# Three late loads of an outer-product kernel move from ScalarE's DMA queue to SyncE's

### What is the reference?

```python
x = inputs.reshape(-1, F, D)                    # (2048, 32, 64)
xt = jnp.transpose(x, (0, 2, 1))
had = jnp.einsum('bhd,bmd->bhmd', xt, xt).reshape(B, F, D, D)
iu, ju = jnp.triu_indices(D, k=1)
y = had[:, :, iu, ju].reshape(B, -1)            # (2048, 32 * 2016)
```

### Which lines change?

The table of loads names, for each of the three late ones, the group before whose store it is issued: 9, 21 and 29. SyncE issues them at these places of its own queue, behind waits for the tiles that held the slots, and ScalarE's loop no longer issues any. The first four loads stay at the head of ScalarE's program.

```diff
-LOADS = ((0, 1), (1, 4), (4, 7), (7, 10), (10, 11), (11, 14), (14, 16))
+LOADS = ((0, 1, None), (1, 4, None), (4, 7, None), (7, 10, None), (10, 11, 9), (11, 14, 21), (14, 16, 29))
...
+        def load(queue, n):
+            t0, t1, _ = LOADS[n]
+            at = slot_of(t0) * STRIDE
+            queue.dma_start(even_odd[:, at:at + (t1 - t0) * STRIDE],
+                            x_tiles[:, t0 * STRIDE:t1 * STRIDE]).then_inc(x_loaded[n], 16)
...
         @block.scalar
...
-            for n, (t0, _) in enumerate(LOADS):
-                if t0 < SLOTS:
-                    load(n)
+            for n, (_, _, before) in enumerate(LOADS):
+                if before is None:
+                    load(act, n)
...
                 double(t)
-                for n, (t0, t1) in enumerate(LOADS):
-                    if t0 >= SLOTS and t1 - 1 - SLOTS == t - DOUBLED:
-
-                        act.wait_ge(lower_computed, len(lower) * first_unit(t - DOUBLED + 1))
-                        load(n)
...
         @block.sync
...
                     c = first_unit(t) + n
+                    for u, (_, t1, before) in enumerate(LOADS):
+                        if c == before:
+
+                            sp.wait_ge(upper_computed, len(upper) * first_unit(t1 - SLOTS))
+                            sp.wait_ge(lower_computed, len(lower) * first_unit(t1 - SLOTS))
+                            load(sp, u)
                     sp.wait_ge(upper_computed, len(upper) * (c + 1))
                     sp.wait_ge(lower_computed, len(lower) * (c + 1))
                     store(t, fields, c % BUFFERS)
```

More of the change, by code:

```diff
@@ L67, in load_of @@
     def load_of(t):
-        return next(n for n, (t0, t1) in enumerate(LOADS) if t0 <= t < t1)
+        return next(n for n, (t0, t1, _) in enumerate(LOADS) if t0 <= t < t1)
     def slot_of(t):
```

### What did one profiled run look like?

How to read it: one execution, slowest core, us unless ns; L and a number is a source line. 1 busy time by engine, 2 the same in 40 slices (tenths; PEclk the granted TensorE clock), 3 DMA queues, 4 the chain that set the end, 5 groups by cost and what they waited for, 6 DMA issues and landing times.

```text
span 1269.0 us, 2462 instructions
## 1 busy us (share of the span) xinstructions
DVE 895.9 (71%) x1107; ACT 32.4 (3%) x34; POOL 731.3 (58%) x1110
## 2 busy tenths in 40 slices
DVE  5776866866577675776776776876866866866862
ACT  1000000000000000000000000000000000000000
POOL 5664655755466564665665664665665665655651
DMA  9999999999999999999999999999999999999998
GB/s 407 440 416 434 449 428 425 449 425 426 434 431 425 445 431 425 423 433 445 423 433 423 445 433 423 425 449 427 426 423 449 429 423 450 427 425 449 423 427 364
DMA packets 10387, 545.42 MB, mean 430 GB/s; under 512 B 1152, under 2 KB 1152, under 8 KB 1152
## 3 DMA queue, kind: packets, MB, share of 16 engines
q1 hardware_dynamic: 9360, 528.49, 96.4%
q10 hardware_dynamic: 1008, 16.78, 3.2%
HBM read 16.78 MB, written 528.48 MB: 430 GB/s over the span
## 4 chain that ended last, share of the span: by engine, by line
DMA 62%; DVE 36%; ACT 0%; issue 0%; DVEq 0%; ACTq 0%
DMA out_dram<-products 62%; DVE products L143 36%; DMA even_odd<-x_dram 0%; ACT even_twice L113 0%; ACT even_twice L114 0%; DVEq L77 0%; DVEq L152 0%; ACTq L125 0%
## 5 line engine op out<-in xcount | busy, mean ns | idle before, releaser
L143 DVE TENSOR_TENSOR products<-even_twice,even_odd 128x976 f32<-128x976 f32 (+18 forms) x1105 | 895.7, 887 | 347.7 <-DMA out_dram<-products 341.2
L168 POOL TENSOR_TENSOR products<-even_odd 128x112 f32<-128x112 f32 (+17 forms) x1105 | 731.0, 710 | 510.0 <-DMA out_dram<-products 505.4
L113 ACT COPY even_twice<-even_odd 128x992 f32<-128x992 f32 x16 | 15.8, 989 | 1058.4 <-DVE products L143 1051.9
L114 ACT COPY even_twice<-even_odd 128x1024 f32<-128x1024 f32 x16 | 16.1, 1009 | 0.0
L121 ACT ACT_TABLE_LOAD x1 | 1.3, 1283 | 2.7 <-issue 2.7
L146 DVE MEMSET even_twice<- 128x32 f32 x2 | 0.1, 85 | 0.8 <-PEq L214 0.8
L170 POOL MEMSET even_odd<- 128x8 f32 x1 | 0.1, 105 | 0.3 <-POOLq L214 0.3
L214 POOL MEMSET const-float32-0.0<- 128x1 f32 x1 | 0.1, 99 | 0.2 <-issue 0.2
L121 ACT COPY warm<-even_odd 128x8 f32<-128x8 f32 x1 | 0.2, 198 | 0.0
L214 POOL MEMSET const-bfloat16-1.0<- 128x1 bf16 x1 | 0.1, 102 | 0.0
L214 POOL MEMSET const-uint8-127<- 128x1 uint8 x1 | 0.1, 102 | 0.0
## 6 DMA issues: line engine op xcount, KB each, us to landing
out_dram<-products SPq DMA_DIRECT2D x63, 8064.0 KB, 24.1
even_odd<-x_dram ACTq DMA_DIRECT2D x4, 3072.0 KB, 27.8
out_dram<-products SPq DMA_DIRECT2D x1, 6048.0 KB, 25.1
even_odd<-x_dram ACTq DMA_DIRECT2D x2, 1024.0 KB, 15.3
even_odd<-x_dram ACTq DMA_DIRECT2D x1, 2048.0 KB, 29.5
out_dram<-products SPq DMA_DIRECT2D x1, 2016.0 KB, 16.4
```

The costliest lines, as they stand in the source:

```text
L113: nc.scalar.copy(twice[:, :, 0:D - 1], even[:, :, 1:D]).then_inc(even_doubled, 1)
L114: nc.scalar.copy(twice[:, :, D - 1:W], even).then_inc(even_doubled, 1)
L143: return nc.vector.tensor_tensor(place(buffer, k, i, m), first, second, MULT)
L168: return nc.gpsimd.tensor_tensor(place(buffer, k, i, m), first, second, MULT)
```

### How long did it take before?

| what | value |
|---|---|
| median of 3 runs | 1271.33 us (1271.22 to 1271.92) |
| the profiled execution, its span | 1270.88 us, 1269.0 us |
| VectorE, GpSimd, ScalarE busy | 71%, 58%, 3% |
| HBM read, written | 16.78 MB, 528.48 MB |
| chain that ended last | DMA out_dram<-products 62%, VectorE products 36% |
| issue of an 8064 KB store to its landing, median | 24.1 us |
| late loads (ScalarE's queue): 1024, 3072, 2048 KB, issued at | 80.8, 312.3, 473.8 us |

### What did the forecast say?

DMA engines were taken to bound the kernel; about half of some 4 us that the late loads cost above their bytes was to come back: 1271.3 - 2.0 = 1269.3 us, range 1266.8 to 1272.5.

### What happened to the run time?

Run time stayed within half a per cent, up by 0.13%.

The changed kernel took 1273.22 us (median of 22 runs, 1272.50 to 1273.73) against 1271.39 us (22 runs, 1270.69 to 1275.19) for the kernel before: a ratio of 1.0013, 95% interval 1.0007 to 1.0018. It is 1.8 us slower. The profiled execution took 1273.60 us, with a span of 1271.8 us.

What follows compares the result with a forecast made beforehand.

Steps and rivals of the forecast that it cites:

- DMA bounds the kernel, and no byte goes away: Wherever the change acts: DMA engines run at 435 GB/s, share 1.00; moving loads to another queue alone leaves the time.
- The new waits, the later places and VectorE's idle time cost nothing: SyncE's waits, loads about four groups later, and VectorE's added idle time were each to cost nothing; VectorE has 5 us spare.
- 4 us above their bytes: Periods around the three late loads: 18.4 us measured against 14.4 us of bytes, with two queues sharing each engine.
- One queue puts each load as a block between two stores: Loads in the stores' queue: no sharing with another queue, so about half of the 4 us comes back, 2.0 us.
- The rival: In one queue engines stop about 1 us at each of six store-load turns, nothing recovered: 1277 us; chance of slower 0.11.

### Why was the prediction wrong?

The main cause of the 1.8 us: the slowest of the 16 DMA engines sets the end of the kernel, and it pays 17.5 us for the three loads in the stores' queue where it paid 15.15 us while they were in ScalarE's queue. (This engine takes 2396 ns for a store packet that the others move in 2380; what a load costs it is the step that its landings make there.) In the stores' queue the packets of a load follow one another, and up to a third of them are slowed: they average 347, 1030 and 730 ns where they took 309, 913 and 611. Slowed packets alone don't settle the time, though. With all 6 MB as one block in ScalarE's queue an average engine lost 19.4 us, against 18.0 in the changed kernel and 16.4 before, but the slow engine paid 15.25 us, and the kernel took 1271.72 us, level with the kernel before.

- **DMA bounds the kernel, and no byte goes away: right.** The time moved by 0.13%, and everything that moved is in how long the engines take over the same bytes.
- **The new waits, the later places and VectorE's idle time cost nothing: right but for a little.** SyncE issued the 3 MB load 0.09 us after the store ahead of it. With the loads four groups earlier in SyncE's queue the kernel took 1272.49 us (1.0010, 1.0001 to 1.0019), so 0.7 of the 1.8 us came back with the place; that is what the slow engine saved on the 1 MB load (2.46 us instead of 3.17). Loads issued one tile later from ScalarE's queue took 1272.06 us in two clusters of runs, with an interval (0.9999 to 1.0016) that spans no change and most of the loss.
- **That the three loads cost 4 us above their bytes, because two queues share each engine: the step that failed.** The 4 us were read from the periods in which stores landed, and those follow whichever engine is last. The engine that sets the end paid 15.15 us for 14.46 us of bytes: 0.7 us of surplus, not 4. The rest fell on engines that had time to spare. Load packets between store packets ran at 309, 913 and 611 ns, their plain lengths; the sharing cost an average engine 1.7 us in longer store packets, and the slow engine little of that. There was no 4 us to get back half of.
- **"One queue puts each load as a block between two stores, as stores already follow one another at the full rate": the second half of the same step.** Loads don't follow stores as stores follow stores. The load packets ran at 347, 1030 and 730 ns, single ones up to 2.5 us; an engine spent 16.9 us on them instead of 14.7.
- **The rival, a stop of 1 us at each of six turns, 1277 us: right in kind and side, too large.** The loads cost 2.3 us more on the slow engine, 0.8 us each. Nor is it a price of the turn: 26 extra loads of 64 KB cost 0.18 us each from either queue. It takes loads of a size: six of 1 MB took 1276.88 us in SyncE's queue and 1272.10 us in ScalarE's; all 6 MB as one block in SyncE's queue took 1270.98 us.

That the slow engine's cost is the time shows in its sums. The last landing less the cost of the late loads on this engine, in the profiles in which it ends last or within 0.3 us of it:

| late loads | cost, us | last landing, us | difference, us |
|---|---|---|---|
| ScalarE's queue, three (before) | 15.15 | 1268.55 | 1253.4 |
| ScalarE's queue, one block | 15.25 | 1268.74 | 1253.5 |
| SyncE's queue, one block | 15.3 | 1268.54 | 1253.2 |
| SyncE's queue, one early, one of 5 MB | 15.7 | 1269.12 | 1253.4 |
| SyncE's queue, three, contiguous rows | 16.4 | 1269.95 | 1253.5 |
| SyncE's queue, three, earlier | 16.8 | 1270.19 | 1253.4 |
| SyncE's queue, three (the change), two profiles | 17.5, 17.5 | 1271.36, 1270.77 | 1253.9, 1253.3 |
| SyncE's queue, six | 22.4 | 1275.82 | 1253.4 |

What is left over stays within 0.7 us while the cost runs over 7 us. In ScalarE's queue three loads, six loads and one block all cost this engine between 14.4 and 15.3 us. With three late or six loads in that queue another engine lands last, by 2.0 and 1.4 us, so there the slow engine doesn't set the time, and those two profiles aren't in the table.

The Trainium skill, "DMA: Bandwidth & Descriptors", section "Issuing engines are not separate DMA queues", says that transfers from several engines run on the same 16 DMA engines and interleave, and that using several issuers saves only the time to issue. The first half agrees with the trace (eight load packets of an engine spread over 19.1 us, a store packet between each two). The second doesn't hold for reads behind writes here: for six loads of 1 MB the issuer's queue made 4.8 us.

Open: why read packets are slowed, and why the slow engine loses less when loads come from the other queue. Following one another isn't the whole reason, since the packets of a 5 MB load were slowed between store packets too. Rows 128 KB apart aren't the main reason (1025 ns a packet from contiguous memory, 1030 without). That an engine waits for reads from a memory busy with other engines' writes is a guess that no run tests. Open too is why an early 1 MB load escaped in one run (310 ns) and less so in another (333 ns), and why the kernel with later loads in ScalarE's queue falls into two clusters of times.

### What carries over to other kernels?

When DMA engines are the limit and stores fill one queue, keep large loads in the other queue; if they must share the queue, issue them as one block rather than in pieces. Here that is a matter of about 1 us for each load of 1 MB and up, of 1271 us in all. When a transfer is split over many engines, don't read a cost from the period between landings: find the engine that sets the end and read what it pays; what an average engine pays doesn't tell it either.

### What did the runs show of the hardware?

- The DMA engines aren't equal: one of 16 takes 2396 ns for a store packet of 64,512 bytes that the others move in 2380 ns. At 0.12 us a store the spread of a store's 16 landings grows from 0.9 us (store 1, in both profiles) to 3.8 us at the end; then the fast engines wait for the slow one, and the period of the whole kernel is 19.14 us.
- Instruction packets also ride on these engines: after the first 60 us there are 17 packets of 8 KB in queue q14, which the page calls instruction (309 ns each), and eight store packets beside them take about 2730 ns instead of 2380. A landing can come late for it: in the profile before, the store that lands at 771.9 us comes 19.8 us after the one ahead of it, where 19.0 us is plain there.
- Loads beside stores lengthen packets in either queue, and not evenly over the engines: one block of 6 MB in ScalarE's queue cost an average engine 19.4 us and the slow one 15.25.
- A store cut into 120 and 8 partitions is far dearer than its bytes: the run with half a group's store cut so took 11.6 us more.
